# The first half's new gate of a recurrent layer: its own scan of the sums, the reset gate as the scale of ScalarE's tanh, and 1 - z on VectorE

### What is the reference?

```python
def _L2_cond_ref(initial_state, inputs, W_ih, W_hh, b_ih, b_hh):
    def cell(h, x):
        gi = x @ W_ih + b_ih
        gh = h @ W_hh + b_hh
        i_r, i_z, i_n = jnp.split(gi, 3, axis=-1)
        h_r, h_z, h_n = jnp.split(gh, 3, axis=-1)
        r = jax.nn.sigmoid(i_r + h_r)
        z = jax.nn.sigmoid(i_z + h_z)
        n = jnp.tanh(i_n + r * h_n)
        h_new = (1.0 - z) * n + z * h
        return (h_new, h_new)
    xs = jnp.swapaxes(inputs, 0, 1)
    _, hs = jax.lax.scan(cell, initial_state, xs)
    return jnp.swapaxes(hs, 0, 1)

x = x + _L0_cond_ref(...)   # top-k mask
x = x + _L1_cond_ref(...)   # attention
x = x + _L2_cond_ref(cond_2048, x, L2_cond_W_ih, L2_cond_W_hh, L2_cond_b_ih, L2_cond_b_hh)
x = x + _L3_cond_ref(...)   # transformer block
```

### What was edited?

In half A the new gate's partial sums and its hidden bias are added by a scan of their own (`n_a_sum`, into SBUF) that doesn't take the reset gate. ScalarE then makes two tanh, one for each tile of 128, with the reset gate as scale and the input's term as bias. VectorE makes `keep` = 1 - z for both halves, where ScalarE made it by a third sigmoid. On VectorE half B's z sum now stands behind the two state scans of half A. PE takes half A's n sums ahead of half B's z sums, and no longer waits for the copy of the input's term.

```diff
 # TensorE
-                low(zb, Z_GATE, second, first, par, opens=True)
-
-                pe.wait_ge(gn_ready[v], nth(i))
                 low(na, N_GATE, first, first, par, opens=True)
                 pe.wait_ge(lo_a[v], nth(i))
+                low(zb, Z_GATE, second, first, par, opens=True)
 # ScalarE
                 act.activation(z[:, A], z_in[:, A, :, LAST], ACT.Sigmoid, scale=1.0 / GS).then_inc(z_a, 1)
-                act.activation(keep[:, A, :, LAST], z_in[:, A, :, LAST], ACT.Sigmoid, scale=-1.0 / GS)
+                for f in range(HALF):
+                    if f == 0:
+                        act.wait_ge(r_a, i + 1)
+                        act.wait_ge(plain_a, i + 1)
+                    act.activation(mix[:, f, :, 0], n_a_sum[:, f, :, LAST], ACT.Tanh, scale=reset[:, f, :, GATED],
+                                   bias=gi[:, i, 2 * KD + f:2 * KD + f + 1]).then_inc(n_a, 1)
                 copy_gi_n(i + 1, 1 - par)
-                act.wait_ge(n_in_a, i + 1)
-                act.activation(mix[:, A, :, 0], n_in[:, A, :, GATED], ACT.Tanh, scale=1.0 / GS).then_inc(n_a, 1)
...
                 act.activation(z[:, Z], z_in[:, Z, :, LAST], ACT.Sigmoid, scale=1.0 / GS).then_inc(z_b, 1)
-                act.activation(keep[:, Z, :, LAST], z_in[:, Z, :, LAST], ACT.Sigmoid, scale=-1.0 / GS)
 # VectorE
-                dve.wait_ge(r_a, i + 1)
                 dve.wait_ge(na_sum, i + 1)
-                chain(n_in[:, A], reset[:, A], flat(n_terms[:, par, 0])).then_inc(n_in_a, 1)
+                dve.tensor_tensor_scan(line(n_a_sum), sum_factor[:].rearrange("p f s -> p (f s)"), flat(na_terms[:, par]),
+                                       0.0, ALU.mult, ALU.add).then_inc(plain_a, 1)
                 dve.wait_ge(z_a, i + 1)
-                dve.tensor_tensor(mix[:, A, :, LAST], z[:, A], old[:, A, :, LAST], ALU.mult).then_inc(old_a, 1)
+                dve.tensor_tensor(mix[:, A, :, LAST], z[:, A], old[:, A, :, LAST], ALU.mult)
+                dve.tensor_scalar(keep[:, A, :, LAST], z[:, A], -1.0, 1.0, ALU.mult, ALU.add).then_inc(kept_a, 1)
                 dve.wait_ge(rb_sum, i + 1)
                 total(r_in[:, Z], given_gates[:, par, R_GATE, Z], rb_bank).then_inc(r_in_b, 1)
+                dve.wait_ge(n_a, HALF * (i + 1))
+                dve.wait_ge(kept_a, i + 1)
+                chain(new_parts[:, 0, A], keep[:, A], line(mix[:, A])).then_inc(hi_a[v], 1)
+                chain(new[:, A], keep[:, A], line(mix[:, A])).then_inc(state_a, 1)
+
                 dve.wait_ge(zb_sum, i + 1)
                 total(z_in[:, Z], given_gates[:, par, Z_GATE, Z], zb_bank).then_inc(z_in_b, 1)
-
-                dve.wait_ge(n_a, i + 1)
-                dve.wait_ge(old_a, i + 1)
-                chain(new_parts[:, 0, A], keep[:, A], line(mix[:, A])).then_inc(hi_a[v], 1)
-                chain(new[:, A], keep[:, A], line(mix[:, A])).then_inc(state_a, 1)
-
-                dve.wait_ge(nb_sum, i + 1)
-                dve.wait_ge(r_b, i + 1)
-                chain(n_in[:, Z], reset[:, Z], flat(n_terms[:, par, 1])).then_inc(n_in_b, 1)
-                dve.wait_ge(z_b, i + 1)
-                dve.tensor_tensor(mix[:, Z, :, LAST], z[:, Z], old[:, Z, :, LAST], ALU.mult).then_inc(old_b, 1)
-
                 dve.wait_ge(state_a, i + 2)
                 dve.tensor_tensor(new_parts[:, 1, A, :, LAST], new[:, A, :, LAST], new_parts[:, 0, A, :, LAST],
                                   ALU.subtract).then_inc(lo_a[v], 1)
 
+                dve.wait_ge(nb_sum, i + 1)
+                dve.wait_ge(r_b, i + 1)
+                chain(n_in[:, Z], reset[:, Z], flat(nb_terms[:, par])).then_inc(n_in_b, 1)
+                dve.wait_ge(z_b, i + 1)
+                dve.tensor_tensor(mix[:, Z, :, LAST], z[:, Z], old[:, Z, :, LAST], ALU.mult)
+                dve.tensor_scalar(keep[:, Z, :, LAST], z[:, Z], -1.0, 1.0, ALU.mult, ALU.add).then_inc(kept_b, 1)
+
                 dve.wait_ge(n_b, i + 1)
-                dve.wait_ge(old_b, i + 1)
+                dve.wait_ge(kept_b, i + 1)
                 chain(new_parts[:, 0, Z], keep[:, Z], line(mix[:, Z])).then_inc(hi_b[v], 1)
```

More of the change, by code:

```diff
@@ L1225, in _ @@
                 act.wait_ge(sum_ready, g + 1)
+                plain = 2 * KD <= g < 2 * KD + KD // 2
                 act.activation(out_of(g), out_bank[g % 4][:], ACT.Identity, bias=col[:, g:g + 1],
-                               scale=GS * UNSCALE).then_inc(out_taken, 1)
+                               scale=UNSCALE if plain else GS * UNSCALE).then_inc(out_taken, 1)
         @block.vector
@@ L1235, in _ @@
             dve.wait_ge(col_ready, 1)
-            dve.tensor_scalar(col[:], col[:], GS, None, ALU.mult).then_inc(col_ready, 1)
+            dve.tensor_scalar(col[:, 0:2 * KD], col[:, 0:2 * KD], GS, None, ALU.mult)
+            dve.tensor_scalar(col[:, 2 * KD + KD // 2:G], col[:, 2 * KD + KD // 2:G], GS, None, ALU.mult)\
+               .then_inc(col_ready, 1)
             for k in range(KD):
@@ L1373, in gru_phase @@
         n_banks = m.ps("sum_n", [P, 2, 2, 4 * P])
-        n_spread = n_banks[:, :, :, 0:HALF * 4 * COPIES].rearrange("p v h (f s c) -> p v h f s c", s=4, c=COPIES)
-        n_terms = n_spread[:, :, :, :, :, 0]
+        na_spread = n_banks[:, :, 0, 0:HALF * 3 * COPIES].rearrange("p v (f s c) -> p v f s c", s=3, c=COPIES)
+        nb_spread = n_banks[:, :, 1, 0:HALF * 4 * COPIES].rearrange("p v (f s c) -> p v f s c", s=4, c=COPIES)
+        na_terms, nb_terms = na_spread[:, :, :, :, 0], nb_spread[:, :, :, :, 0]
+        sum_factor = m.sb("sum_factor", [P, HALF, 3])
+        n_a_sum = m.sb("n_a_sum", [P, HALF, B, 3])
         turned = [ra_bank, rb_bank]
@@ L1380, in gru_phase @@
         r_in_a, r_in_b, z_in_a, z_in_b = (m.sem(s) for s in ("r_in_a", "r_in_b", "z_in_a", "z_in_b"))
-        n_in_a, n_in_b, old_a, old_b = (m.sem(s) for s in ("n_in_a", "n_in_b", "old_a", "old_b"))
+        n_in_b, kept_a, kept_b = (m.sem(s) for s in ("n_in_b", "kept_a", "kept_b"))
         state_a, state_b = m.sem("state_a"), m.sem("state_b")
@@ L1384, in gru_phase @@
         n_a, n_b = m.sem("n_a"), m.sem("n_b")
+        plain_a = m.sem("plain_a")
         grz_ready, kept = m.sem("grz_ready"), m.sem("history_kept")
[L1387 to L1390, removed]
+        hi_a, lo_a, hi_b, lo_b = zip(*(
+            [m.sem(f"{s}_{v}") for s in ("hi_a", "lo_a", "hi_b", "lo_b")] for v in range(2)))
+        past = [range(hi_a[v].num, lo_b[v].num + 1) for v in range(2)]
+        assert all(len(p) == 4 for p in past)
         turn = lambda i: (i // TURN) % 2
@@ L1413, in new_columns @@
             def new_columns(par, half):
-                return n_spread[:, par, half, :, 0:2]
+                return (na_spread, nb_spread)[half][:, par, :, 0:2]
             def low(columns, gate, fs, ks, par, opens=False):
@@ L1499, in copy_gi_n @@
             def copy_gi_n(i, par):
-                act.activation(n_terms[:, par, :, :, GATED],
-                               gi[:, i, 2 * KD:3 * KD].rearrange("p (h f) -> p h f", h=2), ACT.Copy)\
-                   .then_inc(gn_ready[turn(i)], 1)
+                act.activation(nb_terms[:, par, :, GATED], gi[:, i, 2 * KD + HALF:3 * KD], ACT.Copy)
             def copy_gi_rz(i, par):
@@ L1508, in _ @@
             act.wait_ge(made, 1)
-            copy_gi_n(0, 0)
             copy_gi_rz(0, 0)
@@ L1551, in _ @@
                 dve.memset(v[:, :, :, slot], value)
+            for slot, value in ((0, 0.0), (1, 1.0), (2, 1.0 / GS)):
+                dve.memset(sum_factor[:, :, slot], value)
             dve.tensor_scalar(state[:, 0, :, :, LAST], h0[:], HS, None, ALU.mult).then_inc(state_a, 1)
@@ L1555, in _ @@
             for par in range(2):
-                for f in range(KD):
-                    dve.tensor_scalar(n_terms[:, par, f // HALF, f % HALF, 2:3], ones[:],
-                                      b_hh[:, 2 * KD + f:2 * KD + f + 1], None, ALU.mult)
+                for f in range(HALF):
+                    dve.tensor_copy(na_terms[:, par, f, 2:3], b_hh[:, 2 * KD + f:2 * KD + f + 1])
+                    dve.tensor_scalar(nb_terms[:, par, f, 2:3], ones[:],
+                                      b_hh[:, 2 * KD + HALF + f:2 * KD + HALF + f + 1], None, ALU.mult)
+            dve.tensor_copy(nb_terms[:, 0, :, GATED], gi[:, 0, 2 * KD + HALF:3 * KD])
             dve.tensor_copy(parts[:, 0, 0, :, :, LAST], state[:, 0, :, :, LAST]).then_inc(hi_a[0], 1)
@@ L1581, in _ @@
                 v = turn(i + 1)
+                dve.wait_ge(ra_sum, i + 1)
                 dve.wait_ge(grz_ready, i + 1)
-                dve.wait_ge(ra_sum, i + 1)
                 total(r_in[:, A], given_gates[:, par, R_GATE, A], ra_bank).then_inc(r_in_a, 1)
```

### What did one profiled run look like?

How to read it: one execution, slowest core, us unless ns; L and a number is a source line. 1 busy time by engine, 2 the same in 40 slices (tenths; PEclk the granted TensorE clock), 3 DMA queues, 4 the chain that set the end, 5 groups by cost and what they waited for, 6 DMA issues and landing times. The chain is left out here.

```text
span 1974.8 us, 125425 instructions; the slowest of 8 cores (1959.5 to 1974.8 us)
## 1 busy us (share of the span) xinstructions
PE 1817.1 (92%) x52978; PEld 1558.3 (79%) x52978; DVE 1280.8 (65%) x8351; ACT 1086.4 (55%) x6529; POOL 128.2 (6%) x90
## 2 busy tenths in 40 slices
PE   3857788899999999999999999999999999798988
PEld 3223564799999999999999999999999999445655
DVE  4566893477777777777777777776666666535752
ACT  2225883566666666666666666665555555223532
POOL 1226900000000000000000000000000000300001
PEclk9999899999999999999999999999999999898999
DMA  6202200111111112221122121114200000113211
GB/s 203 81 0 69 62 2 1 34 54 54 45 53 54 54 43 54 54 54 44 54 54 52 46 54 54 54 44 130 73 1 1 1 1 1 45 43 117 75 43 54
DMA packets 62383, 99.21 MB, mean 50 GB/s; under 512 B 6131, under 2 KB 38899, under 8 KB 61686
## 3 DMA queue, kind: packets, MB, share of 16 engines
q1 hardware_dynamic: 62198, 97.39, 17.2%
HBM read 71.68 MB, written 25.69 MB: 49 GB/s over the span
## 5 line engine op out<-in xcount | busy, mean ns | idle before, releaser
L1433 PE MATMUL gru_sum_n<-gru_state_parts,w_hh_hi 128*128 128x32 f16 x8192 | 488.3, 176 | 0.0
L1422 PE MATMUL gru_sum_n<-gru_state_parts,w_hh_lo 128*128 128x32 f16 x8192 | 488.3, 176 | 0.0
L1422 PEld LDWEIGHTS gru_sum_n<-gru_state_parts,w_hh_lo 128*128 128x128 f16 x8192 | 348.9, 96 | 0.0
L1433 PEld LDWEIGHTS gru_sum_n<-gru_state_parts,w_hh_hi 128*128 128x128 f16 x8192 | 348.9, 96 | 0.0
L1422 PE MATMUL gru_sum_rb<-gru_state_parts,w_hh_lo 128*128 128x32 f16 x4096 | 264.4, 178 | 18.1 <-DVEq L1566 7.3
L1516 ACT ACTIVATE gru_reset_gate<-gru_r_in 128x2 f32<-128x2 f32 x512 | 106.2, 207 | 284.2 <-DVE gru_r_in L1571 284.2
L1433 PE MATMUL gru_sum_za<-gru_state_parts,w_hh_hi 128*128 128x32 f16 x4096 | 257.4, 176 | 0.7
L1422 PE MATMUL gru_sum_ra<-gru_state_parts,w_hh_lo 128*128 128x32 f16 x4096 | 257.4, 176 | 0.0
L1422 PE MATMUL gru_sum_za<-gru_state_parts,w_hh_lo 128*128 128x32 f16 x4096 | 257.2, 176 | 0.0
L1433 PE MATMUL gru_sum_ra<-gru_state_parts,w_hh_hi 128*128 128x32 f16 x4096 | 257.2, 176 | 0.0
L1422 PE MATMUL gru_sum_zb<-gru_state_parts,w_hh_lo 128*128 128x32 f16 x4096 | 257.1, 176 | 0.0
(11 more groups left out here) (327 smaller groups left out, 4279.8 us busy)
## 6 DMA issues: line engine op xcount, KB each, us to landing
gru_given_w<-in_L_cond_qkv_w SPq DMA_DIRECT2D x48, 256.0 KB, 4.1
w_qk_parts<-gru_parts_w SPq DMA_DIRECT2D x32, 256.0 KB, 2.9
gru_given_w<-in_L_cond_ffn_w SPq DMA_DIRECT2D x32, 256.0 KB, 3.9
w_parts<-gru_parts_w SPq DMA_DIRECT2D x32, 256.0 KB, 3.0
dit_w_qk<-w_qk_parts SPq DMA_DIRECT2D x16, 512.0 KB, 3.6
room<-w_parts SPq DMA_DIRECT2D x2, 4096.0 KB, 16.8
edge_ada_room<-in_L_cond_ada_w SPq DMA_DIRECT2D x4, 1024.0 KB, 12.6
w_v_parts<-gru_parts_w SPq DMA_DIRECT2D x16, 256.0 KB, 3.1
```

Of the source, the lines that this page charges most:

```text
L1422: mm = pe.matmul(columns[:, j, 0], w_hh[1][:, k, c:c + P], parts[:, par, 0, k, :, LAST].broadcast_to([P, COPIES]), start=opens, stop=False ...
L1433: mm = pe.matmul(columns[:, j, :, 0:COPIES // 2], w_hh[0][:, k, c:c + P], parts[:, par, :, k, :, LAST].broadcast_to([P, 2, COPIES // 2]), ...
```

### How fast was the old version?

| | before |
|---|---|
| median of 3 runs | 1981.23 us (1976.17 to 1982.29) |
| profiled execution, its own time | 1976.49 us |
| its span, slowest core | 1974.8 us (cores 1959.5 to 1974.8) |
| PE busy | 1817.1 us, 92% |
| PE weight loads busy | 1558.3 us, 79% |
| VectorE busy | 1280.8 us, 65% |
| ScalarE busy | 1086.4 us, 55% |
| window 600 to 1600 us, within the recurrence | PE 991.20 us busy (x36965), VectorE 692.27, ScalarE 615.86, PE clock 1.00 |

### What was expected?

PE was taken to bound the recurrence; minus 0.07 us a step in half A and slightly under plus 0.07 in half B summed to about minus 0.005, minus 3 us, giving 1978 us, range 1948 to 2004.

### What happened to the run time?

The edit cost 9.6% of the run time.

The changed kernel takes 2163.86 us (median of 6 runs, 2159.6 to 2184.49) against 1978.53 us for the kernel before in the same 6 rounds: ratio 1.0958, 95% interval 1.091 to 1.1006. It is 185 us slower. The profiled execution of it took 2177.77 us, with a span of 2176.1 us on the slowest core. (In the experiments further down, medians of few runs hold some disturbed executions; the ratios leave those out, so read the ratios and the matmul counts first.)

A forecast was written before the change was run, and what follows sets the result against it.

The forecast's parts named there:

- PE bounds the recurrence, with one hole a step that ends with half A's new state: PE's weight loads stop before the next step's first group until half A's new high part arrives; 69.6 us in all.
- The scan leaves the chain: In half A both tanh start at 904.00, the second ends near 904.31, and the state scan could begin at 904.34.
- VectorE's queue holds half A's state scan: Other VectorE work ahead delays that scan to near 904.37; still 0.07 us a step gained, 36 us in 512 steps.
- Half B's z gate comes late: Half B's z sum moves to about 904.55; its state reaches PE at 905.46, due 905.39: a new hole of about 0.07 us.
- The strongest way to slower: VectorE's queue limits A's gain to 0.04 us, B's chain stalls PE by 0.09: plus 0.05 us a step, 2006 us.

### Why was the prediction wrong?

The prediction was 1978 us, no change; measured were 2164, 9.6% more. The main cause is half A's new gate: two tanh, each with a scale column and a bias column, together take 0.66 us in the chain that PE waits for, where a scan and one tanh took 0.40. With the old form of that gate put back alone the kernel took 2004.8 us, so this part cost about 159 of 185 us. With the two tanh kept, but with constants in place of the columns, it took 2025 us, so the columns alone make 139 us. The second cause is half B's z sum behind half A's state scans: put back ahead of them alone, the kernel took 2092 us, so it cost 63 to 72 us (by matmul counts and by medians). A third part, unseen in the prediction, gave about 35 back.

Point by point:

- *PE bounds the recurrence, with one hole a step that ends with half A's new state.* Right for the kernel before: 172 us of idle time stand before that weight load now, 70 before. The changed kernel has two more holes: one a step ahead of half B's columns, and one every sixth step of 0.29 us, which the prediction did not have and whose cause is open.
- *The scan leaves the chain, the two tanh start when the reset gate is there, the second 0.10 us behind the first, ends 0.31 us after the first's start.* This step failed. They do start near then (0.06 us after the reset sigmoid's end), but the pair takes 0.66 us. I had priced a tanh like those of this stage, about 207 ns and 0.10 us apart, all of which have an immediate scale (a constant in the instruction). These two have columns. With both operands as immediates and nothing else changed the tanh took 195 ns, the pair 0.29 us and the kernel 2025 us; with one column 287 ns, 0.48 us and 2070 us; with two 379 ns, 0.66 us and 2164 us. So 92 ns a column, and the second instruction starts 0.28 us after the first in place of 0.10.
- *VectorE's queue holds half A's state scan; 0.07 us a step are gained.* This failed too. The queue wasn't the limit in the changed kernel: VectorE stood idle 0.29 us until the state scan, and the hole grew by 0.21 us a step. VectorE was the limit once the tanh were short: there the state scan started 0.13 us after the tanh's end, 0.11 after keep's, and 0.18 after the start of half B's r sum, which I had put at about 0.09. So it came 0.47 us after the reset sigmoid's end, as before the change, and the gain from taking the scan out of the chain was nothing. That version's hole was still 0.07 us smaller than before (0.11 against 0.18), which is as much as the turned waits of the last point give.
- *Half B's z gate comes late, and PE gets a hole of 0.07 us before half B's columns.* Right in kind, half in size; the hole was 0.14 us, and 0.124 us a step went when the z sum was put back. The chain z sum, sigmoid, product, keep ran as forecast, but the state scan starts 0.10 us after keep's end, where I had 0.03.
- *The strongest way to slower, 2006 us: half A gains only 0.04 us a step and half B's hole costs 0.09.* It named the second cause and not the first. The kernel with one tanh in half A and the late z sum took 2004.8 us, but that the two times are so close is luck: there half B cost 0.125 and the turned waits gave 0.067.
- *Not in the prediction:* the change also turns the two waits ahead of half A's first scan around, in two lines that the diff as printed leaves out. That alone, in the kernel before, made the step 0.07 us shorter and the kernel 2% faster (1943.8 us).

The account per step, from matmul counts: before 2.598 us; waits turned 2.530; with keep on VectorE and PE's order as well 2.536; with the z sum late 2.661; with the two tanh 2.962. The last step is 0.301, of which 0.278 go when the operands are immediates. The 0.023 that stay may be the hole every sixth step (up to 0.05), which every version with the two tanh shows and no other; that was not tested.

The trace of before had the price. Among its ScalarE groups are two with one element per partition, with a bias column and with both; and three of 512 elements from PSUM, without a column, with a bias, and with both:

```profile
L1923 ACT ACTIVATE dit_keys<-dit_bank,dit_qk_b 128x512 f16<-128x512 f32 x16 | 10.9, 680 | 1.5 <-PE dit_bank L511 1.5
L1918 ACT ACTIVATE dit_V<-dit_bank 128x512 f16<-128x512 f32 x16 | 9.6, 598 | 37.5 <-PE dit_bank L511 37.5
...
L279 ACT ACTIVATE room<-edge_x_bank,small_mod 128x512 f32<-128x512 f32 x4 | 3.1, 766 | 1.3 <-PE edge_x_bank L355 1.3
...
L264 ACT ACTIVATE dit_mod<-edge_col_sum,edge_ada_shift 128x1 f32<-128x1 f32 x16 | 2.5, 308 | 0.9 <-PE edge_col_sum L324 0.9
...
L253 ACT ACTIVATE small_mod<-edge_emb_sum,edge_emb_shift,edge_emb_scale 128x1 f32<-128x1 f32 x8 | 2.0, 330 | 0.0
```

598, 680 and 766 ns are 82 and 86 for a column each; 205 ns for the tanh of two elements plus two of these is 373. The rows of one element, 308 and 330 ns (from PSUM), don't give so clean a step, but both lie far over the 188 to 207 ns of this stage's sigmoids and tanh. Put into the prediction's own sum, as an estimate: two tanh of 0.37 us that overlap by 0.09, as two sigmoids in a row did before (started 0.10 us apart, 0.19 long), make a pair of 0.65 us. Started at 904.00, where the scan of before started, it would end at 904.65 and let the state scan start near 904.68 in place of 904.44: a loss near 0.24 us a step in place of a gain of 0.07.

The Trainium skill has nearly the same price: "ScalarE: Activation LUTs", section "What ACT_TABLE_LOAD costs", puts an activation with immediate scale and bias at 186 ns plus 0.833 ns an element, each column operand at about 93 ns more, and the overlap of two in a row at about 93 ns. The runs agree within 10 ns: 195, 287 and 379 ns, and two of 379 in 0.66 us, an overlap of 0.10.

### What carries over to other kernels?

Price an instruction by a row with the same kinds of operands, not by its neighbour with the same function: on tiny tiles each operand column adds about half the price of the bare instruction (92 ns on 195), and folding a multiply into the activation can cost more than the scan that it saves. Where two engines hand small results back and forth, ask of every moved instruction which chain it now stands in: the z sum was harmless at its old place, and cost 0.12 us a step at its new one, behind two scans that wait for something else. And read a diff for what looks like nothing: which of two waits comes first was worth 2% here.

### What did the runs show of the hardware?

- Turning two waits around changed when VectorE starts. With the late wait (PE's sums) written last, next to the scan, the scan started 0.08 us after PE's next group of weight loads (903.56 against 903.48); with the late one first and the long-fulfilled one next to the scan, 0.01 after (1201.88 against 1201.87). The effect is shown by the swap alone; what in the engine makes it was not tried. First the kernel before, then the same with the waits turned:

```profile
903.48 0.17 PEld L1422 LDWEIGHTS gru_sum_rb<-gru_state_parts,w_hh_lo 128*128 128x128 f16 x4
...
903.56 0.17 DVE L1571 TENSOR_TENSOR_SCAN gru_r_in<-gru_given_gates,gru_sum_ra 128x6 f32<-128x6 f32 x1 [0.23 <-PE gru_sum_ra L1433]
```

```profile
1201.87 0.17 PEld L1422 LDWEIGHTS gru_sum_rb<-gru_state_parts,w_hh_lo 128*128 128x128 f16 x4
1201.88 0.17 DVE L1571 TENSOR_TENSOR_SCAN gru_r_in<-gru_given_gates,gru_sum_ra 128x6 f32<-128x6 f32 x1 [0.21 <-PE gru_sum_ra L1433]
```

- A scan that waits for keep, a TENSOR_SCALAR on VectorE itself, started 0.10 to 0.11 us after its recorded end (1203.03 to 1203.13, and 1201.22 to 1201.33 with immediate operands), while a VectorE subtraction that waits for a scan of VectorE started 0.03 after (1202.45 to 1202.48). Why isn't known; it was not isolated. The two state scans have two waits ahead of them, with the one for keep, which is fulfilled last or nearly so, written next to the scan, and that is the order that cost 0.07 us in the point above; no run turned these two around.
- The granted clock of PE didn't enter in the recurrence. In the same 1000 us core 6 at 1.00 (the level of 2.4 GHz) got through 32411 matmuls, and the slowest core, at 0.94 on average, through 32400. From 800 to 1000 us the slowest core had 0.82 on average and made 6489 matmuls, where core 6 at 1.00 made 6478; in the 200 us before, at 0.95, it had made 6466. That it is the holes that hide the clock isn't shown: with one tanh in half A and the z sum put back, cores at 0.96 and 1.00 got through 37851 and 37880. The slowest core's span was 29 us longer than core 6's all the same, and its clock behind the recurrence lower (0.79 against 0.97 from 1900 to 2000 us).

The slowest core of the changed kernel, core 3, in the windows view:

```profile
core 3: us, PE busy (x) PEld busy (x) DVE busy (x) ACT busy (x) POOL busy (x), PEclk, DMA share, GB/s
600.00:1600.00 1000.00, 918.53 (x32400) 858.42 (x32397) 698.09 (x5703) 678.16 (x3677) 0.00 (x0) 0.94 0.16 49
```

```profile
800.00:1000.00 200.00, 183.81 (x6489) 171.92 (x6486) 140.88 (x1147) 136.92 (x743) 0.00 (x0) 0.82 0.15 45
```
